# Row of heads of the second and third layer: three ring banks and two banks for the weighted values, where it was four and one

**Profiler page.** The page is one execution under the profiler, slowest core; times in us unless marked ns, Lnnn a source line. Parts: engine busy times, 40 slices in busy tenths (PEclk is TensorE's granted clock), DMA queues, the critical chain, the costliest instruction groups (busy, mean ns, idle before and its releaser), DMA issues. The chain is left out here.

```text
span 2114.7 us, 40016 instructions
## 1 busy us (share of the span) xinstructions
PE 1861.7 (88%) x15076; PEld 1318.6 (62%) x15076; DVE 1559.6 (74%) x2959; ACT 1212.9 (57%) x2017; POOL 971.2 (46%) x961
## 2 busy tenths in 40 slices
PE   3289999999999998769999999989989999778758
PEld 3246665666656564448677777767778888644444
DVE  3368777787787874568789999988988888655345
ACT  0156566565666563348666777767767777522322
POOL 1137667576676665137556766673324331000000
PEclk7589999999999999879789999999999999889979
DMA  1200000000000000455444444544444445033623
GB/s 52 78 27 29 15 15 15 14 17 14 28 15 15 1 1 22 134 44 126 115 125 109 105 104 93 119 104 111 111 111 107 107 128 131 2 88 91 153 77 90
DMA packets 85465, 150.38 MB, mean 71 GB/s; under 512 B 26560, under 2 KB 62672, under 8 KB 80540
## 3 DMA queue, kind: packets, MB, share of 16 engines
q1 hardware_dynamic: 80950, 128.83, 25.2%
q10 hardware_dynamic: 4326, 19.02, 3.3%
HBM read 119.94 MB, written 27.88 MB: 70 GB/s over the span
## 5 line engine op out<-in xcount | busy, mean ns | idle before, releaser
L1048 DVE CUSTOM_DVE_ANT_0 attn_prob<-attn_score,heads_bias 100x1444 f32<-100x1444 f32 x256 | 424.2, 1657 | 103.5 <-PE attn_score L843 101.1
L971 ACT ACTIVATE attn_prob<-attn_prob,attn_nmax 100x1444 f32<-100x1444 f32 x256 | 384.2, 1501 | 146.7 <-DVE attn_nmax L1048 139.8
L1366 POOL TENSOR_TENSOR attn_acc<-attn_acc,attn_z 121x400 f32<-121x400 f32 (+2 forms) x352 | 366.3, 1041 | 68.0 <-ACT attn_z L1529 19.9
L853 PEld LDWEIGHTS attn_ring<-k_ident,attn_prob 100*121 100x121 f32 (+1 forms) x3072 | 377.2, 192 | 27.3 <-issue 6.3
L1522 ACT ACTIVATE attn_z<-attn_score,attn_bias 121x400 f32<-121x400 f32 (+2 forms) x416 | 246.6, 593 | 228.5 <-PE attn_score L1403 225.6
L853 PE MATMUL attn_ring<-k_ident,attn_prob 100*121 100x100 f32 (+1 forms) x3072 | 376.2, 274 | 0.1
L1414 PE MATMUL attn_av<-attn_z,attn_V 121*128 121x400 f32 (+2 forms) x832 | 354.1, 511 | 0.0
L1403 PE MATMUL attn_score<-attn_Q,attn_kT 128*121 128x400 f32 (+2 forms) x832 | 351.0, 505 | 3.3 <-DVE attn_rm L1591 3.2
L1591 DVE SCALAR_TENSOR_TENSOR attn_rm<-attn_score,attn_bias,attn_rm 121x400 f32<-121x400 f32 (+2 forms) x384 | 242.4, 631 | 125.3 <-ACT attn_z L1522 121.7
L784 POOL TENSOR_TENSOR attn_pT<-attn_pT,heads_GT 121x400 f32<-121x400 f32 x216 | 221.3, 1042 | 148.6 <-ACT attn_pT L964 148.4
L964 ACT COPY attn_pT<-attn_ring 121x400 f32<-121x400 f32 x408 | 198.3, 490 | 97.4 <-PE attn_ring L853 85.2
(11 more groups left out here) (425 smaller groups left out, 2483.3 us busy)
## 6 DMA issues: line engine op xcount, KB each, us to landing
heads_stack<-keyparts SPq DMA_DIRECT2D x192, 270.8 KB
keyparts<-heads_kparts SPq DMA_DIRECT2D x16, 1083.0 KB, 5.3
ffn_G<-gates SPq DMA_DIRECT2D x56, 200.0 KB, 3.6
heads_keys<-ctxT ACTq DMA_DIRECT2D x14, 722.0 KB, 7.9
ctxT<-attn_ctxT SPq DMA_DIRECT2D x8, 722.0 KB, 3.3
attn_kT<-ctxT SPq DMA_DIRECT2D x8, 722.0 KB, 9.9
attn_ctx<-in_ctx SPq DMA_DIRECT2D x8, 665.5 KB
attn_V<-in_ctx SPq DMA_DIRECT2D x8, 665.5 KB
```

The costliest lines, as they stand in the source:

```text
L853: i_ = nc.tensor.transpose(ps[0:kc, x * T:(x + 1) * T], prob[:, s % NP, c0:c0 + kc], ident[0:T, 0:T])
L971: nc.scalar.activation(p, p, ACT.Exp, bias=nmax[:, n % 2, h_:h_ + 1], scale=-1.0, accum_out=den[:, n % 2, h_:h_ + 1]).then_inc(prob_ready, 1)
L1048: v.tensor_tensor_reduce(prob[:, s % NP, :], s_ps[0:T, 0:S2], bias[n % 2][:], 1.0, FLT_MAX, ALU.add, ALU.min, nmax[:, n % 2, h_:h_ + 1]).t ...
L1366: nc.gpsimd.tensor_tensor(a[0:kc, :], a[0:kc, :], zz[0:kc, c, :], ALU.add).then_inc(summed, 1)
```

**Timings so far.**

| what | before |
|---|---|
| median of 3 runs | 2118.95 us |
| the profiled execution, its own time | 2116.41 us |
| its span in the trace, mean granted TensorE clock | 2114.7 us, 0.928 |
| TensorE busy / VectorE / ScalarE / GpSimd | 88% / 74% / 57% / 46% |
| `masked` L1048, VectorE, x256 | 424.2 us, 1657 ns each |
| turning L853, TensorE, x3072 | 376.2 us |
| scores L843, TensorE, x768 | 218.0 us |
| weighted values L873, TensorE, x6144 | 191.4 us |
| VectorE's plain copies of turned jobs L1067, x192 | 103.8 us, 568 ns each |

**Task.**

```python
x = x + tanh(g_xattn[1]) * L1_xattn(layernorm(x), ctx, ctx, group_prob, mask, ...)
x = x + tanh(g_ffn[1])   * L1_ffn(layernorm(x), ...)
x = x + tanh(g_xattn[2]) * L2_xattn(layernorm(x), ctx, ctx, ...)
# L1_xattn, for each batch entry and head h:
logits = q[h] @ k[h].T / sqrt(8) + (1 - mask) * -1e9      # 100 x 1444
attn   = softmax(logits) * group_prob
out    = concat_h(attn @ v[h]) @ wo_k + wo_b
# L2_xattn: softmax(q[h] @ k[h].T * 8**-0.5 + attn_mask, padding masked) @ v[h], then @ Wo.T + bo
```

**Change tried.** The ring has three banks instead of four (`NR`, which also sets how far back `take` looks). The weighted values of even and odd units go to two banks instead of one, and the first values of unit `n` wait for the division of unit `n - 2` instead of that of unit `n - 1`. Order and amount of the work stay.

```diff
-    H, G, GW, U, NR, NP = NH, 4, 4, 3, 4, 3
+    H, G, GW, U, NR, NP = NH, 4, 4, 3, 3, 3
...
-            r_ps, o_ps = s_.banks("ring", NR), s_.banks("av", 1)[0]
+            r_ps, o_ps = s_.banks("ring", NR), s_.banks("av", 2)
...
                             if j == 0 and n:
                                 pe.wait_ge(dve_out, ring.emptied(0, ("V2", n), "v"))
-                                pe.wait_ge(y_ready, n)
+                            if j == 0 and n >= 2:
+                                pe.wait_ge(y_ready, n - 1)
...
-                                i_ = nc.tensor.matmul(o_ps[32 * g:32 * g + 32, j * T:(j + 1) * T],
+                                i_ = nc.tensor.matmul(o_ps[n % 2][32 * g:32 * g + 32, j * T:(j + 1) * T],
...
-                        v.tensor_tensor(Y[:], o_ps[:, 0:GW * T], Y[:], ALU.mult).then_inc(y_ready, 1)
+                        v.tensor_tensor(Y[:], o_ps[n % 2][:, 0:GW * T], Y[:], ALU.mult).then_inc(y_ready, 1)
```

**Predicted.** The prediction took TensorE to bound the row of units. It summed 36 us for layer 2 and 51 us, three quarters of 69 for layer 1 and the feed-forward, to 87 us and forecast 2206 us, range 2165 to 2245.

**After the run.** The edit cost 8.0% of the run time.

| | before | after |
|---|---|---|
| median of 4 runs | 2117.05 us (2113.48 to 2120.36) | 2287.2 us (2273.43 to 2301.21) |
| ratio | | 1.0804, 95% interval 1.0729 to 1.088 |
| the profiled execution, its own time | 2116.41 us | 2301.21 us |
| its span, mean granted TensorE clock | 2114.7 us, 0.928 | 2299.5 us, 0.888 |

A forecast was written before the change was run, and what follows sets the result against it.

The forecast's parts named there:

- stops of TensorE: Row of units: extra jobs waiting for their bank stop TensorE, 36 + 51 = 87 us in sum.
- some clock besides: TensorE: its longer gaps may also cost some granted clock; no size was given.
- K and V in layer 2: Layer 2: K0, K2, V0 and V1 wait for VectorE's copy in 7 units, 28 x 1.3 = 36 us.
- K and V in layer 1: Layer 1: K0, V0 and V1 wait 23 times, K0 and V0 1.0 to 1.3 us, V1 2 net; about 33 us.
- T behind S: Feed-forward, two extras in a step: T waits for a job of VectorE, 2 us, 7 times.
- R behind Q: Two extras in a step: R waits for a job of VectorE, about 1.2 us, 8 times.
- H and A: Two feed-forward jobs: together they add about 12 us.
- VectorE's own lateness in layer 1: Layer 1: VectorE has late work of its own, so three quarters of 69 us count, 51.
- The second bank for the weighted values: A unit's first values no longer wait for the division of the unit before: counted as nothing.

**Why the prediction was wrong.**

The prediction said 2206 us: 87 us of stops of TensorE, and in half a sentence without a price "some clock besides". The kernel takes 2287 us. The direction, the place and the mechanism of the stops were right, and their total was near, though some of its terms were off; the step that failed is the sum, which held no term for the granted clock. In its place the runs show 110 us more of TensorE's busy time for the same matmuls.

**The main cause.** Each step turns one head's probabilities in three ring jobs, and some steps add an extra job (keys K, values V, the feed-forward's). With three banks the extra takes the bank of the first turned job of its own step. Where VectorE empties that one, it does so only behind its 1.66 us maximum, and TensorE stands for 1.1 us or more. These stops, and the lower clock that TensorE was granted behind many of them, make the kernel 170 us slower. Shown by a kernel with all four ring banks in which only the extras wait for the job three places back: 2272.9 us, a ratio of 1.076. And shown from the other side by letting ScalarE empty that first job, which spares 67 of the 83 extras that wait so: the cost of three banks falls from 170 to 59 us (2182.2 us, against 2123.2 with four banks and the same sharing).

**The stops, in total, came near.** I put them at 87 us. The trace of the kernel after has 74 us more of TensorE's idle time in the row of units. With the granted clock held at the level of before by extra transposes behind each wait, the stops measure 88 us. That the total fits is in part luck, as the pieces show, from the waits of the kernel after:
- K and V in layer 2, forecast 28 x 1.3 = 36 us: 22.1 + 14.4 = 36.5 us in 26 waits. But one of these is the 7.3 us in which VectorE was late with the next unit's queries; the kernel before paid 5.1 us for the same at its scores. The other 25 make 29.2 us, 1.2 us each.
- K and V in layer 1, forecast 33 us: 17.9 + 8.6 = 26.5 us in 22 waits. I had taken the second V at 2 us; it too stood for about 1.2.
- T behind S (the feed-forward's turning of its tokens, the second extra of its step), forecast 14 us: it waited 20.1 us in all before and 30.8 after (26.5 + 1.6 for VectorE's emptying, 2.7 for the rounded tokens), so 11 us.
- R behind Q (the turning of the divisors), forecast 8 x 1.2 = 10 us: 7.1 + 2.7 = 9.8 us in 8 waits.
- H and A, two more jobs of the feed-forward, forecast 12 us: about nothing. H waited 4.7 us in all before and 5.3 after; A, which follows T's long stop at the lower clock, never waited. With transposes behind the waits, one A one step behind a stop of 4.30 us did, for 1.11 us; the clock was full again by then.
- That VectorE's own lateness in layer 1 hides part of it, forecast 18 us: the scores' wait for the maximum fell from 19.8 to 6.1 us, 14 us, but 5 of them are the wait in layer 2 that moved to V.

**The clock was left out, and it was about as large.** TensorE ran the same 15076 matmuls in 1971.6 us instead of 1861.7. That is 110 us of the 185 between the two profiled executions, and the profiled execution of after was the slowest of its four. The granted clock of the row fell from 0.95 to 0.87. Two kernels with three banks bound it another way: without added work 2271 us at clock 0.900, and with 85 us of transposes added and the stops left empty 2290 us at 0.931. TensorE's idle time in the row did not shrink by it (122.2 and 131.7 us), so the added work paid for all but 19 us of itself through the clock, and at least 66 us of the 155 us that the smaller ring costs are clock. The Trainium skill, "TensorE: Matmul & The Clock Gate", Terms, puts the penalty at the time that the clock is throttled times the share of pulses withheld. An estimate by it, from the mean clocks: 2299.5 x 0.112 - 2114.7 x 0.072 = 105 us; the trace agrees, with 110 us more of busy time.

**Where the clock fell** could have been feared from the profile of before: in layer 1, busy 93.51 us in 100, it was already at 0.96 only, while layer 2, busy 100.00, had 1.00. In layer 1, TensorE ran at the lower of its two levels (1.2 instead of 2.4 GHz) behind each of T's seven waits of 2.8 to 3.2 us. After, layer 1 is busy 85.81 us in 100 at 0.83. T's eight stops (mostly 4.3 us), four of R's of 1.4 us and the one of 7.3 us are each followed by a stretch at the lower level, where twelve turning transposes take 2.60 us instead of 1.41; behind one T it held for two steps where before it held for one. Late layer 2, which has only the stops of 1.1 to 1.2 us, is busy 92% and stays at 1.00. So the longer stops, T's above all, seem to cost more than their own time; no kernel took them away alone, so this is read from the traces and not tested. It fits the kernel in which ScalarE empties the first job: it keeps the stops of T and R, 20 us more of idle time, and loses 39 us of busy time. How busy TensorE is does not tell the clock: with transposes behind the waits the same 100 us of layer 1 are busy 83.43 us at 0.96. The Trainium skill, "TensorE: Matmul & The Clock Gate", What's actually happening, says that activity of the engine releases the throttle; the trace agrees in so far as the transposes behind the waits, which close no gap, brought 0.900 back to 0.931. The stops alone don't settle it: the kernel after ran at the lower level from about 951 to 1012 us behind stops of no more than 1.1 us, and it stayed there (granted clock 0.50) although TensorE was busy 57.91 us of 58. By the turning, 2.60 against 1.41 us, that one stretch cost some 27 us, an estimate; with three ring banks and one bank for the values the row left the lower level at 967 us. Why it came there, and not in late layer 2, stays open.

**The second bank for the weighted values** was counted as nothing. No first value of a unit waited for a division, before or after, and with three ring banks but still one bank for the values TensorE is idle 122.2 us in the row against 117.9 for the whole change. That kernel took 2270.6 us (ratio 1.0656 to 1.0753), the whole change 2287.2 (1.0729 to 1.088): nothing gained, and whether up to a per cent is lost through the clock isn't settled. The Trainium skill, "Perfetto Trace Analysis", Matmul Optimizations, advises to use all 8 PSUM banks. Both kernels do (3 + 4 + 1 and 3 + 3 + 2); what decided here is which job has to wait for which.

**What to carry to other kernels.**

Where a ring of banks is shared by jobs that several engines empty, write down for each job which job it waits for and where that one stands in its engine's order; one place less in the ring turned a job of the step before into one of the own step, at about 1.2 us each for keys and values. In a stretch that TensorE bounds, give a new stop a second price: look in the timeline of before at what follows the stops that are there already. Where the same matmuls take longer behind them, as behind T here, a longer stop costs more than itself; in this case the clock cost about as much as all the stops. When such a cost is to be split, add harmless matmuls until the clock is the old one: what is left is the stops.

**What the runs showed that I had not expected.**

- Work that nobody needs made the kernel faster: with 664 transposes into an unused bank ahead of the waits, three ring banks took 2216.3 us instead of 2270.6.
- The clock came back (0.900 to 0.931) even where the transposes stood behind the waits and the stops stayed open, of 1.11 us and of 4.3 us alike.
- The four runs of the whole change spread from 2273 to 2301 us, with mean clocks from 0.898 to 0.888. It isn't the stops that spread: with the transposes ahead of the waits the four runs took 2215.4 to 2217.3 us, and behind them, with the stops open, 2287.2 to 2290.9.
- VectorE was late in one place, with two conversions of 3.04 and 3.32 us whose medians are 0.2 and 0.3 us. Before, TensorE stood 5.1 us for it, after, 7.3 us, and both times it ran at the lower clock behind it. Why they took so long stays open.
